# Prefix sums of the k features: three ones matmuls become GpSimd adds and one ones matmul

### What does this kernel compute?

```python
q = jnp.tanh(einsum('btd,hdo->btho', query, W_Q)) * (PI / 4)
k = jnp.tanh(einsum('btd,hdo->btho', query, W_K)) * (PI / 4)
cos_k, sin_k = (jnp.cos(k), jnp.sin(k))
cos_q, sin_q = (jnp.cos(q), jnp.sin(q))
...
cos_K = jnp.cumsum(cos_k, axis=1)
sin_K = jnp.cumsum(sin_k, axis=1)
denom = cos_q * cos_K + sin_q * sin_K + EPS
heads = heads / denom
```

### What does the change do?

GpSimd writes three sums of `fk` (chunk 0; chunks 0 and 1; chunks 0 to 2) into a new buffer as soon as `fk` is ready, as the first thing in its work for a batch. `k_sums` keeps the causal matmul alone. A single ones matmul on the three sums, 96 columns wide, completes `sums_ps`; it stands after `turn_k` in TensorE's order and signals `s_cumk`.

```diff
+        fk_sum = sb("fk_sum", [P, C - 1, H * FEAT])
...
+            def sum_features(b):
+
+                pool.wait_ge(s_fk, done(b, 1, 1))
+                if b.reg is not None or b.fixed > 0:
+                    pool.wait_ge(s_cumk, done(b + -1, 1, 1))
+                one = cst[:, C_ONES:C_ONES + 1].to_broadcast([P, H * FEAT])
+                nc.gpsimd.tensor_tensor(fk_sum[:, 0, :], fk[:, 0, :], one, ALU.mult)
+                nc.gpsimd.tensor_tensor(fk_sum[:, 1, :], fk[:, 0, :], fk[:, 1, :], ALU.add).then_inc(s_fksum1, 1)
+                pool.wait_ge(s_fksum1, done(b, 1, 1))
+                nc.gpsimd.tensor_tensor(fk_sum[:, 2, :], fk_sum[:, 1, :], fk[:, 2, :], ALU.add).then_inc(s_fksum, 1)
+
             def run(b):
                 fixed = b.reg is None
+                sum_features(b)
                 if not (fixed and b.fixed == BATCHES - 1):
                     norm_rstd(0, b + 1, 0)
...
                 pe.wait_ge(s_fk, done(b, 1, 1))
                 mm(sums_ps, causal, fk[:, :, :].rearrange("p c n -> p (c n)"), start=True, stop=False)
-                n = H * FEAT
-                for c in range(C - 1):
-                    later = C - 1 - c
-                    last = mm(sums_ps[:, (c + 1) * n:C * n].rearrange("p (c n) -> p c n", n=n), ones,
-                              fk[:, c, :].unsqueeze(1).to_broadcast([P, later, n]), start=False, stop=(c == C - 2))
-                last.then_inc(s_cumk, 1)
+
+            def earlier_k_sums(b):
+
+                pe.wait_ge(s_fksum, done(b, 1, 1))
+                mm(sums_ps[:, H * FEAT:C * H * FEAT], ones, fk_sum[:, :, :].rearrange("p c n -> p (c n)"),
+                   start=False, stop=True).then_inc(s_cumk, 1)
...
                 k_sums(b)
                 turn_k(b)
+                earlier_k_sums(b)
                 if not first:
                     states(b)
```

More of the change, by code:

```diff
@@ L214, in tower @@
             sem(n) for n in ("proj_mm", "h2_ready", "h2_bias_added", "ffn_mm", "out_ready"))
+        s_fksum1, s_fksum = sem("k_feature_sum2"), sem("k_feature_sums")
         s_stored = [sem(f"stored{i}") for i in range(2)]
```

### What did one profiled run look like?

How to read it: one execution, slowest core, us unless ns; L and a number is a source line. 1 busy time by engine, 2 the same in 40 slices (tenths; PEclk the granted TensorE clock), 3 DMA queues, 4 the chain that set the end, 5 groups by cost and what they waited for, 6 DMA issues and landing times.

```text
span 390.3 us, 8642 instructions
## 1 busy us (share of the span) xinstructions
PE 379.8 (97%) x3316; PEld 345.8 (89%) x3316; DVE 285.0 (73%) x577; ACT 193.8 (50%) x375; POOL 85.1 (22%) x136
## 2 busy tenths in 40 slices
PE   8889999999999999999999999999999999999996
PEld 5577888899989999899998999899998999988995
DVE  5838858788748886588848886587857887389674
ACT  3547665545546444465555455364544555463210
POOL 5600050004500071002700054001800004001322
PEclk9989999999999999999999999999999999999999
DMA  6700020001110020100210010100201000100011
GB/s 204 212 7 1 3 57 0 2 0 29 30 56 0 3 58 2 54 2 2 55 55 2 0 43 16 55 0 2 57 20 36 2 0 2 55 0 2 2 55 55
DMA packets 8273, 12.04 MB, mean 31 GB/s; under 512 B 1050, under 2 KB 6960, under 8 KB 8240
## 3 DMA queue, kind: packets, MB, share of 16 engines
q1 hardware_dynamic: 6288, 5.94, 4.6%
q0 software_dynamic: 1536, 4.33, 4.1%
q10 hardware_dynamic: 416, 1.28, 1.0%
HBM read 7.36 MB, written 4.19 MB: 30 GB/s over the span
## 4 chain that ended last, share of the span: by engine, by line
PE 90%; ACT 4%; DVE 3%; DMA 1%; issue 1%; ACTq 0%; DVEq 0%
PE ps L377 84%; PE ps L449 3%; PE ps L412 2%; DMA wts<-in_wqkv 1%; ACT k_group L725 1%; DVE wts L1006 1%; ACT q_group L725 1%; ACT wo_hi L725 0%; ACT st_hi L725 0%; DVE st L907 0%; PE ps L417 0%; DVE h L924 0%; ACT at_hi L725 0%; DVE y_lo L943 0%; DVE wts L1062 0%
## 5 line engine op out<-in xcount | busy, mean ns | idle before, releaser
L1006 DVE TENSOR_TENSOR wts<-ps,cst 128x512 f32<-128x512 f32 x128 | 84.1, 682 | 2.7 <-PE ps L377 2.5
L377 PE MATMUL ps<-wo_hi,at_hi 128*128 128x256 f32 x256 | 73.6, 287 | 0.0
L377 PE MATMUL ps<-wo_lo,at_hi 128*128 128x256 f32 x256 | 72.1, 282 | 0.0
L377 PE MATMUL ps<-wo_hi,at_lo 128*128 128x256 f32 x256 | 71.8, 280 | 0.0
L333 POOL TENSOR_TENSOR ln_ve<-ln_mv,cst 128x2 f32<-128x2 f32 (+1 forms) x33 | 7.0, 213 | 287.3 <-DVE ln_mv L936 265.9
L377 PE MATMUL ps<-wqkv_hi,y_hi 128*128 128x352 f32 x192 | 64.8, 337 | 0.6 <-DVE y_lo L943 0.6
L377 PE MATMUL ps<-wts,V 128*64 128x128 f32 x1024 | 63.0, 276 | 0.0
L377 PE MATMUL ps<-wqkv_lo,y_hi 128*128 128x352 f32 x192 | 62.2, 324 | 0.0
L377 PE MATMUL ps<-wqkv_hi,y_lo 128*128 128x352 f32 x192 | 62.0, 323 | 0.0
L1030 DVE TENSOR_TENSOR at_lo<-ps,at_hi 128x512 fp32r<-128x512 f32 x64 | 43.9, 686 | 23.8 <-ACT at_hi L725 23.5
L734 ACT ACTIVATE V<-ps,ln_rstd 128x352 f32<-128x352 f32 x64 | 35.4, 555 | 49.5 <-PE ps L377 49.5
(11 more groups left out here) (90 smaller groups left out, 602.3 us busy)
## 6 DMA issues: line engine op xcount, KB each, us to landing
out_h<-outb SPq DMA_DIRECT2D x7, 512.0 KB, 2.8
wts<-in_wqkv ACTq DMA_DIRECT2D x1, 1056.0 KB, 5.6
outb<-in_wo SPq DMA_DIRECT2D x1, 1024.0 KB, 8.5
emb<-in_table,idx_cur POOLq DMA_INDIRECT x32, 2.8
raw_ff<-in_wff SPq DMA_DIRECT2D x1, 256.0 KB, 2.8
out_h<-outb SPq DMA_DIRECT2D x1, 256.0 KB, 2.1
out_h<-outb SPq DMA_DIRECT2D x2, 128.0 KB, 1.7
cst<-in_consts ACTq DMA_DIRECT2D x1, 198.5 KB, 2.7
```

The lines of the kernel that those rows point to most:

```text
L377: return nc.tensor.matmul(*args, skip_group_check=True, **kw)
L1006: tt(wts[:, c % 2, g * HG:(g + 1) * HG, :], ps[:, 5 + n % 2, :].rearrange("p (h t) -> p h t", t=P), causal.unsqueeze(1).to_broadcast([P, H ...
```

### How fast was the old version?

| | before |
|---|---|
| time, median of 3 runs | 391.4 us (390.72 to 391.59) |
| profiled execution: its own time, its span | 392.14 us, 390.3 us |
| PE busy (share of the span) | 379.8 us (97%) |
| DVE busy | 285.0 us (73%) |
| ACT busy | 193.8 us (50%) |
| POOL busy | 85.1 us (22%) |
| share of PE in the chain that ended last | 90% |

### Faster or slower?

The change made the kernel slower, by 0.45% in the first measurement and 0.29% in the second.

A forecast was written before the change was run, and what follows sets the result against it. The prediction took TensorE's order of matmuls as the bound: up to 0.40 us a batch saved by four removed passes, taken back by waits for `k_rep` and GpSimd's sums, so no gain, 391.6 us, between 389.8 and 393.6 us.

The forecast's parts named there:

- TensorE's order is the bound: TensorE, busy 97% of the span, waits for no other engine in middle batches; its order of matmuls sets a batch's length.
- four passes are worth at most 0.40 us a batch: Sums in TensorE's order: four of eight passes go, at 0.10 us each, 3.2 us in all at most.
- Two waits take the gain back: Between sums and states: waiting for `k_rep` and GpSimd's three dependent steps takes most back; states start at 205.87, not 205.84 us.
- the prediction's faster side: GpSimd's short operations overlap, the ones matmul does not wait, up to 0.2 us a batch won, 389.8 us; faster by over 0.2%: 0.27.
- The 0.17 us of idle time ahead of the states stays: TensorE ahead of the states: the present 0.17 us of idle time is kept behind the ones matmul's two passes.
- GpSimd's operations take about 280 ns each: GpSimd's dependent steps on 32 columns: about 280 ns each, interpolated from 214 ns on 2 columns and 1,293 ns on 512.
- the sums reach TensorE 1.14 us behind the first load of the causal matmul: GpSimd's sums are there near 205.4 us and reach TensorE near 205.5 us; the first weight load is at 204.36 us.
- The strongest way to the slower side: GpSimd held up beside VectorE's 0.43 us copy to `k_rep`: 0.3 us more per batch, 2.4 us over 8, about 393.8 us.
- VectorE's later denominator is hidden: VectorE's denominator starts up to 0.4 us later; the turning of q, well behind it, is expected to hide that.
- The sum, no gain and 391.6 us: Whole kernel: removed passes and new waits nearly cancel, giving 391.6 us; chance of staying within 0.2%: 0.36.
- the side with the largest chance: Whole kernel slower by over 0.2%: chance 0.37, against 0.36 for within 0.2% and 0.27 for faster.

### Why was the prediction right where it acts, and what it left out?

The main cause of the slower time is where the new buffer was put. Declared ahead of `at_hi` and `at_lo`, which the projection loads as weights, it moved them, and 69 projection passes behind the turning of q, which the change does not touch, took 0.10 to 0.11 us longer in every middle batch (9.76 us before, 9.86 us after). With the unused buffer alone in the old kernel the time rose from 391.07 to 391.74 us (ratio 1.0019, 1.0002 to 1.0036) and a middle batch from 45.09 to 45.21 us. With the whole change and the buffer declared last the time was 391.31 us against 391.10 us (ratio 1.0008, 0.9988 to 1.0027) and the batch 45.09 us again, while the change as it stands took 392.25 us beside it. The place of the buffer is so worth 0.94 us (392.25 less 391.31 us) of the 1.15 us between the medians of the changed kernel and the kernel before. The traces say the same with less noise: from the copy to `k_rep` of the second batch to that of the eighth it was 270.41 us before, 271.28 and 271.16 us in two executions of the change, and 270.41 us with the buffer declared last. The first measurement, 393.06 us against 390.77 us (ratio 1.0045, 1.0028 to 1.0063), lies higher, but its interval overlaps that of the second (1.0029, 1.0009 to 1.0049). Why moved addresses change the pace is open.

- *TensorE's order is the bound, and four passes are worth at most 0.40 us a batch.* Right. With two ones matmuls left out and nothing added the stretch from the sums to the states fell from 1.48 to 1.05 us and the time to 387.9 us (ratio 0.9906), 3.2 us less. The passes were on the path.
- *Two waits take the gain back: for the copy to `k_rep`, and for GpSimd's three steps.* Right in place and sum. The changed trace shows 0.16 us and 0.22 us of idle time there, and the states start 1.50 us behind the sums' first load, where 1.51 us was forecast and 1.48 us was the old value. With TensorE's wait for GpSimd taken away (the ones matmul then read the features themselves) the stretch fell to 1.25 us and the time to 390.16 us, which is the prediction's faster side: it had put up to 0.2 us a batch on a wait that does not come. With the ones matmuls only moved behind the turning it grew to 1.64 us and the kernel took 392.74 us.
- *The 0.17 us of idle time ahead of the states stays.* Nearly: the last load of the new ones matmul ended at 204.98 us and the states' first one began at 205.08 us, 0.10 us. From the first ones load on it took 0.40 us, where two passes and the idle time had been put at 0.37 us.
- *GpSimd's operations take about 280 ns each, and the sums reach TensorE 1.14 us behind the first load of the causal matmul.* The arrival was right: TensorE's load of them started 1.10 us after that first load. The parts were not. The second and third operation took 250 ns, and the first 457 ns in the mean. The groups of GpSimd's instructions in the changed kernel (count, busy us, mean ns, idle before):

```profile
L356 POOL TENSOR_TENSOR fk_sum<-fk,cst 128x32 f32<-128x32 f32 x8 | 3.7, 457 | 85.5 <-ACT fk L764 85.5
L359 POOL TENSOR_TENSOR fk_sum<-fk_sum,fk 128x32 f32<-128x32 f32 x8 | 2.0, 252 | 0.6
L357 POOL TENSOR_TENSOR fk_sum<-fk 128x32 f32<-128x32 f32 x8 | 2.0, 250 | 0.0
```

- *The strongest way to the slower side, GpSimd held up beside VectorE's copy by 0.3 us a batch.* The hold-up came, and the loss it was priced for did not. In all eight batches the first operation began 0.05 to 0.14 us behind the start of the copy and ended 0.10 us behind the copy's end, so it took 380 ns when it began late and 480 ns when it began early, while the copy kept its 0.43 us. Two batches of the changed kernel:

```profile
113.12 0.43 DVE L963 COPY k_rep<-fk 128x512 f32<-128x512 f32 x1 [1.23 <-ACT fk L764]
113.27 0.38 POOL L356 TENSOR_TENSOR fk_sum<-fk,cst 128x32 f32<-128x32 f32 x1 [11.17 <-ACT fk L764]
```

```profile
158.33 0.43 DVE L963 COPY k_rep<-fk 128x512 f32<-128x512 f32 x1 [1.23 <-ACT fk L764]
158.38 0.48 POOL L356 TENSOR_TENSOR fk_sum<-fk,cst 128x32 f32<-128x32 f32 x1 [11.02 <-ACT fk L764]
```

A length that follows the copy's end speaks against the operation's kind (it is a multiplication, the others are additions) as the reason. Shorter later operations and quicker signals made up for the hold-up against the sum of the forecast. But some 0.2 us of it (480 less 250 ns, an estimate) is about the 0.22 us that TensorE waits, so it may well be what kept the change from a gain. The Trainium skill, page "SBUF — State Buffer", section "Who interferes with whom", says that when a VectorE instruction in a two-port mode, which a copy can be, meets one of GpSimd, the one issued first holds the shared ports for its whole instruction and the other is blocked. The operation that ends only behind the copy agrees with that; no run here took the copy away to show it.

- *VectorE's later denominator is hidden.* Right as far as a wait goes: it started 0.49 us later, where up to 0.4 us was forecast (1.67 us behind the first load of the sums, 203.58 to 205.25 us, and 1.18 us before, from 204.36 us to the first row here), yet the copy to `q_rep` ended at 207.18 us and TensorE turned it at 208.55 us, with no wait. The start of the denominator before and after:

```profile
205.54 0.29 DVE L958 TENSOR_TENSOR prod<-fq,ps 128x128 f32<-128x128 f32 x1 [0.78 <-PE ps L377]
```

```profile
205.25 0.29 DVE L973 TENSOR_TENSOR prod<-fq,ps 128x128 f32<-128x128 f32 x1 [1.26 <-PE ps L391]
```

- *The sum, no gain and 391.6 us, 0.2 us over the 391.4 us then known of the kernel before.* The step that failed is the unspoken one that what the diff does not touch keeps its pace. The stretch came out as forecast, and the rest of the batch grew by 0.12 us through addresses: measured were 2.3 us and 1.15 us over the kernel before. That the time still lies in the range and on the side with the largest chance (0.37 for slower) is luck: the prediction's only reason for a loss of this size was GpSimd's hold-up, priced at 2.4 us, and the loss came from the addresses, for which it had no term.

### What carries over to other kernels?

Passes taken out of the limiting engine are worth their time only if what follows is ready: here the waits for a copy and for three short GpSimd operations filled the hole to within 0.02 us. A new buffer is a change of its own where allocation runs in order: declare it behind the others, or time it empty in the old kernel, before reading a difference of a few tenths of a per cent as the work of the code. When a trace shows that the changed stretch is even and the period is not, compare the untouched pieces one by one.

### What did the runs show of the hardware?

Moving tensors in SBUF by 384 bytes per partition changed the pace of TensorE's projection passes from 118.4 to 119.4 ns in the mean, with no wait for another engine to be seen. The piece of 69 passes took 9.76 us in all six middle batches of the kernel before and of the change with its buffer declared last, and 9.86 to 9.87 us in all six of the four traces with the buffer ahead. Whether it is the weights that moved (`at_hi`, `at_lo`) or another tensor behind the buffer that counts was not tried, nor which distance. The section of the Trainium skill named above says that TensorE waits for no other engine at its SBUF ports; no run here tests that, and it gives no price for an address. The pace does not hang on addresses alone: in the two kernels that had no new buffer but other matmuls ahead of the piece it took 9.84 us in five of six middle batches, and 9.76 and 9.80 us in the first.

GpSimd's first operation, 32 columns wide, ended 0.10 us behind VectorE's copy in all eight batches of the changed kernel and took 380 to 480 ns, where the next one of the same width took 250 ns; the copy, which began first each time, took 0.43 us as without GpSimd beside it.
